# A graph network on one core: GpSimd's look-ups and scatters put ahead of the second norm, VectorE's comparisons put between row additions

## The edit

In GpSimd's step the look-ups (steps 1 to 7) and the scatters now stand between the additions to x and the second norm's rows. VectorE's comparisons from step 2 on stand inside `z_tiles`, ahead of the third and of the fourth tile (places 2 and 3), and run to step 11 instead of step 7. The records are made in step 12 in three parts: ahead of `z_tiles`, ahead of its third tile and ahead of its fourth. The scatters follow in steps 13 to 16, the load for the records moves to the end of step 11, and the hardware loop is gone: all steps are written out.

```diff
-        LOOP_START, LOOP_END = 8, NG - 6
-        COUNTED = {(1, 0): (0, 1, 14), (1, 1): (0, 14, ET), (2, 1): (1, 1, 8), (3, 1): (1, 8, 11), (4, 1): (1, 11, 14),
-                   (5, 1): (1, 14, 16), (6, 1): (1, 16, 18), (7, 1): (1, 18, ET)}
+        LOOP_START = LOOP_END = NG - 8
+        COUNTED = {(1, 0): (0, 1, 14), (1, 1): (0, 14, ET), (2, 2): (1, 1, 4), (2, 3): (1, 4, 7), (3, 2): (1, 7, 8),
+                   (3, 3): (1, 8, 10), (4, 2): (1, 10, 11), (4, 3): (1, 11, 12), (5, 2): (1, 12, 13), (5, 3): (1, 13, 14)}
+        COUNTED.update({(t - 8, 3): (1, t, t + 1) for t in range(14, ET)})
...
-            with eng.Fori(lo, hi) as i:
...
+            def in_gap(place):
+                count_pass(place)
+                if isinstance(s, int) and s == LOOP_END:
+                    dve_records(dve, c, place)
+
             def z_tiles(part, j0):
                 for q in range(2):
                     j = j0 + q
+                    if j0:
+                        in_gap(j)
                     dve.wait_ge(A["xb"], 4 * s + j + 1)
...
             if isinstance(s, int) and s == LOOP_END:
-                dve_records(dve, c)
+                dve_records(dve, c, 0)
...
                     nc.gpsimd.tensor_tensor(Z[par][:, j, :], Z[par][:, j, :], row(R_L0B2), ALU.add).then_inc(A["xb"], 1)
+            if isinstance(s, int) and 1 <= s <= 7:
+                pool_look_up(pool, 6 * s - 6, min(6 * s, 2 * ET))
+            if isinstance(s, int) and s in RECORDS:
+                pool_records(pool, *RECORDS[s])
             if has(s, "B"):
...
-        RECORDS = {LOOP_END + k: (10 * k, 10 * k + 10) for k in range(4)}
+        RECORDS = {LOOP_END + 1 + k: (10 * k, 10 * k + 10) for k in range(4)}
...
                 pool_step(pool, st_, s, par)
-                if isinstance(s, int):
-                    if 1 <= s <= 7:
-                        pool_look_up(pool, 6 * s - 6, min(6 * s, 2 * ET))
-                    if s in RECORDS:
-                        pool_records(pool, *RECORDS[s])
```

More of the change, by code:

```diff
@@ L208, in node_steps @@
                 k = st_.end
-            lo, hi = LOOP_START // 2, LOOP_END // 2
-            with eng.Fori(lo, hi) as i:
[L211 to L218, removed]
             for s in range(LOOP_END, STEPS):
@@ L1145, in sp_records_back, with dve_records, dve_record_ranks @@
                     sp.dma_start(bk[ET:NB, q:q + 1], v[P - 1, :, col:col + 1]).then_inc(rec_back, 16)
-        def dve_records(dve, c):
+        def dve_records(dve, c, part):
+            less_d, eq_d, less_s, eq_s = (found[:, :, :, k] for k in range(4))
+            if part == 0:
+                dve_record_ranks(dve, c, less_d, eq_d, less_s, eq_s)
+            elif part == 2:
+                dve_record_sources(dve, c, less_d, less_s)
+            elif part == 3:
+                dve_record_columns(dve, c, less_s)
+        def dve_record_ranks(dve, c, less_d, eq_d, less_s, eq_s):
             dve.wait_ge(keys_in, 16 * 4)
@@ L1151, in dve_records @@
             dve.wait_ge(looked_up, 16 * 2 * ET)
-            less_d, eq_d, less_s, eq_s = (found[:, :, :, k] for k in range(4))
             nc.vector.tensor_copy(cnts[:, 0, :], eq_d[:, 0, :])
@@ L1160, in dve_records, with dve_record_sources @@
             link(dve, c, nc.vector.tensor_scalar_min(own[:, 0:2, :], own[:, 0:2, :], 1.0))
+        def dve_record_sources(dve, c, less_d, less_s):
             link(dve, c, nc.vector.tensor_scalar_add(own[:, 2, :], v20[:, 2, :], float(E)))
@@ L1170, in dve_records, with dve_record_columns @@
             link(dve, c, nc.vector.tensor_tensor(own[:, 4, :], own[:, 4, :], v20[:, 2, :], ALU.add))
+        def dve_record_columns(dve, c, less_s):
             link(dve, c, nc.vector.tensor_scalar(own[:, 5, :], own[:, 0, :], -float(FAR), float(FAR), ALU.mult,
@@ L2941, in step @@
                     sp.dma_start(w32s[:, :], w32).then_inc(s_w1, 16)
-                if isinstance(s, int) and s == LOOP_END + 3:
+                if isinstance(s, int) and s == LOOP_END + 5:
                     sp_records_back(sp)
@@ L3008, in step @@
                         i.then_inc(wm_rdy, 1)
-                    if s == LOOP_END + 4:
+                    if s == LOOP_END + 6:
                         dve_records_back(dve, c)
```

## The computation

```python
agg = lambda v: segment_sum(v[src], dst) / max(count(dst), 1)
# layer 0
h = relu(agg(x) @ W1_l.T + b1 + x @ W1_r.T)
x = ln(x + agg(h) @ W2_l.T + b2 + h @ W2_r.T)
# layer 1, ten times from out = x; rows are src here, columns dst
out = (x * b + (segment_sum(sup * out[dst], src) + out) * a) / denom
x = ln(x + out)
# layer 2, attention over the edges into a node, then a small feed-forward net
x1 = ln(x + attention(x, src, dst) @ Wo) * ln1_g + ln1_b
x = ln(x + ln(x1 + relu(x1 @ W1 + b1) @ W2 + b2) * ln2_g + ln2_b)
# layer 3: x0 is the first 128 columns of x, v the other 384 as 128 vectors
n1 = sqrt(sum(v * v) / 3)
g = silu([x0, n1] @ W_g1 + b_g1) @ W_g2 + b_g2
self_x = linear([g[:, :128], v * g[:, 128:]])
x = ln(2 * x + linear(segment_sum(messages(x, edges), dst) + self_x))
```

## Where the time went without the edit

| | us |
|---|---|
| median of 3 runs (lowest to highest) | 2782.85 (2775.96 to 2785.2) |
| the profiled execution | 2781.79 |
| its span, first to last instruction | 2780.0 |
| busy in it: PE, DVE, POOL, ACT | 2290.1 (82%), 1806.6 (65%), 1135.8 (41%), 1008.9 (36%) |
| one step of the node phase with no preparation in it (step 12) | 45.4 |

### Profiler output for the unedited kernel

One profiled execution on the slowest core, in us unless ns is written; L12 is line 12 of the kernel. 1 busy time (PEld: TensorE's weight loads), 2 busy tenths in 40 slices (PEclk: granted clock), 3 DMA queues, 4 the chain that ended last, 5 costly groups with the idle time before them and its releaser, 6 DMA issues.

```text
span 2780.0 us, 28864 instructions
## 1 busy us (share of the span) xinstructions
PE 2290.1 (82%) x9582; PEld 1197.5 (43%) x9582; DVE 1806.6 (65%) x3856; ACT 1008.9 (36%) x1735; POOL 1135.8 (41%) x869
## 2 busy tenths in 40 slices
PE   8999999999999689996076766739998898389786
PEld 4455555555555345453031211214444553254465
DVE  7999888888878861445753433544567658557753
ACT  2354545454555432210432322321121132265553
POOL 2766654455675724301645665620210201233222
PEclk9999999999999889998587988869999697599898
DMA  7333443333343435325744645670210202222221
GB/s 245 99 103 105 118 121 120 104 118 108 108 111 104 129 95 167 104 76 165 206 139 134 175 131 155 153 222 10 67 48 27 73 1 74 75 71 69 57 57 53
DMA packets 214547, 298.62 MB, mean 107 GB/s; under 512 B 100006, under 2 KB 100501, under 8 KB 213018
## 3 DMA queue, kind: packets, MB, share of 16 engines
q1 hardware_dynamic: 108186, 213.98, 25.7%
q0 software_dynamic: 106240, 83.12, 12.1%
HBM read 171.66 MB, written 160.65 MB: 120 GB/s over the span
## 4 chain that ended last, share of the span: by engine, by line
PE 56%; DVE 20%; issue 7%; POOL 6%; DMA 5%; ACT 5%; SPq 1%; POOLq 0%; DVEq 0%; ACTq 0%
PE bank L2031 8%; PE bank L320 8%; PE bank L1010 7%; PE bank L304 5%; POOL arena L1624 4%; PE bank L2627 3%; PE bank L296 3%; PE bank L990 2%; PE bank L311 2%; DMA arena<-y_table,ids 2%; DVE st L642 2%; POOL arena L1102 2%; PE bank L312 2%; PE bank L2510 2%; DMA x_table<-arena 2%
## 5 line engine op out<-in xcount | busy, mean ns | idle before, releaser
L1102 POOL DMA_INDIRECT arena<-x_table,idd x120 | 152.0, 1267 | 648.2 <-DVE arena L2297 157.1
L1678 PE MATMUL bank<-arena 125*125 125x512 f32 x360 | 207.5, 709 | 108.6 <-DMA arena<-y_table,ids 103.7
L2031 PE MATMUL bank<-arena 128*125 128x512 f32 x640 | 293.7, 614 | 1.4 <-DVE Md L2251 0.7
L304 PE MATMUL bank<-arena 128*125 128x512 f32 x640 | 285.2, 599 | 8.6 <-DMA ident<-ident_in 8.6
L1624 POOL DMA_INDIRECT arena<-y_table,ids x180 | 229.6, 1276 | 153.1 <-DMA y_table<-arena 101.0
L320 PE MATMUL bank<-arena 128*125 128x512 f32 x640 | 278.5, 593 | 2.1 <-ACT arena L517 1.8
L1852 DVE SCALAR_TENSOR_TENSOR arena<-arena,v,bank 125x512 f32<-125x512 f32 x180 | 134.3, 746 | 188.1 <-PE bank L1678 180.0
L811 POOL TENSOR_TENSOR arena<-arena,rowv 125x512 f32<-125x512 f32 x80 | 99.5, 1278 | 315.4 <-DVE arena L725 201.7
L1018 ACT ACTIVATE arena<-bank 128x500 f32<-128x500 f32 (+1 forms) x210 | 114.6, 589 | 279.3 <-PE bank L962 145.4
L1010 PE MATMUL bank<-arena 128*125 128x512 f32 x480 | 208.8, 593 | 0.0
L1729 ACT ACTIVATE bank<-arena 125x512 f32<-125x512 f32 x180 | 107.6, 600 | 267.5 <-DVE arena L1852 262.4
(11 more groups left out here) (404 smaller groups left out, 4417.4 us busy)
## 6 DMA issues: line engine op xcount, KB each, us to landing
y_table<-arena SPq DMA_DIRECT2D x36, 896.0 KB
p_table<-arena SPq DMA_DIRECT2D x25, 896.0 KB
z_table<-arena SPq DMA_DIRECT2D x25, 896.0 KB
x_table<-arena SPq DMA_DIRECT2D x25, 896.0 KB
arena<-x_cols SPq DMA_DIRECT2D x20, 1000.0 KB, 6.4
arena<-x SPq DMA_DIRECT2D x20, 896.0 KB
out<-arena SPq DMA_DIRECT2D x20, 896.0 KB
x_by_src<-arena SPq DMA_DIRECT2D x5, 896.0 KB
```

Source lines behind the costliest of these rows:

```text
L304: i = nc.tensor.matmul(b[0:P, :], xT[:, k, j * P:(j + 1) * P], W1r[:, k, :], start=k == 0, stop=k == KC - 1)
L1102: nc.gpsimd.indirect_dma_start(out=dst, out_offset=None, in_=table, in_offset=bass.IndirectOffsetOnAxis(ap=idx, axis=0), bounds_check=limi ...
L1678: nc.tensor.matmul(bank[t % RING1][0:P, :], Ss[:, t, :], V1[:, t, :], start=False, stop=True, skip_group_check=True).then_inc(P_sum, 1)
L2031: i = nc.tensor.matmul(b[0:P, :], fT[:, k, j * P:(j + 1) * P], W[:, k, :], start=k == 0, stop=k == KC - 1)
```

## Timing with the edit

The edit saved 0.77% of the run time.

The kernel after takes 2762.8 us (median of 6 runs, 2755.4 to 2769.7) against 2784.0 (6 runs, 2776.0 to 2792.2): a ratio of 0.9923, 95% interval 0.9900 to 0.9945. It is faster by 21 us, and 2762 was forecast.

A forecast was written before the change was run, and what follows sets the result against it. TensorE's own 45.4 us bounds a node step; anything above is its waits or lost clock. Gain 24.6 less 4.5 for the records is 20.1; 2781.8 less 20.1 gives 2762 us, range 2751 to 2774.

The forecast's parts named there:

- Steps 4 to 8 and 14 to 16, gain 24.6: Node phase: with look-ups and scatters behind GpSimd's additions, these steps fall to about 45.4 us, 15.3 plus 9.3 us gained.
- Second norm not late: GpSimd's second norm starts when it did; in step 1, the tight one, under 1 us late, costing nothing.
- Comparisons, load and loop at 0: Comparisons fit VectorE's waits between row additions; the records' load and the written-out loop cost nothing: 0 us each.
- The records, price 4.5: Step 12: records made between row additions, partly beside GpSimd's instructions, lose 4.0 us plus 0.5 for step 13's late start.
- the upper bound of 8: Records' loss in step 12 if one instruction is held through all four GpSimd additions and a lower-clock stretch follows: 8 us.
- Rival A: Records in step 12 fit the waits and hide: gain 24 to 25 us, time 2757; chance 0.16.
- B: Records or additions cost more, with a held instruction, lower-clock stretch and leftovers: gain 10 to 16, time 2769; chance 0.17.
- the rule weighed there: Trainium skill: VectorE and GpSimd share a port lock, held for one whole instruction; by it the records lose 4.0 us.
- The edge phases: After the node phase: untouched, starting earlier as a whole; a change of more than 5 us would make the forecast wrong.
- Rival C: Lower-clock stretches in the edge phases eat the gain, with the records' cost at its worst: 2775 to 2785; chance 0.06.
- Rival D: Look-ups and scatters, now beside VectorE's squares, delay them as additions did: slower, 2795 us; chance 0.03.

## Looking back

### Why the prediction was right

- **Steps 4 to 8 and 14 to 16, gain 24.6.** Right, to 0.1 us a step, and GpSimd's order by itself does it, for the look-ups' steps as for the scatters' (steps 15 to 17 of that kernel: 45.5). The mechanism is seen at each link: additions before the step's start, squares 1.85, root's wait 2.6.
- **Second norm not late.** Right where it was said to be tight (step 1: GpSimd still waits 0.60 us). But the next tight place was step 3, with 6.20 us left, which the prediction passed over; the doubled look-ups found it.
- **Comparisons, load and loop at 0.** Right for the loop. For the comparisons the steps that hold them agree, and in the kernel with them alone step 19 came 4 us beyond the range expected, by steps that hold none.
- **The records, price 4.5.** Step 12 was 49.8 and 48.7 us in the two profiles (48 to 50 had been said), step 13 was 47.4 and 46.1 (near 46). The pieces came out nearly as worked out: parts of 2.5, 8.3 and 1.9 us against 2.6, 8.4 and 1.8. That is 12.7 against 5.0 of VectorE's waits, 7.7 late; TensorE waited 2.7 of it instead of 4.0, so it bore 5.0 and not 3.8: that term was mis-sized. In the first profile a lower-clock stretch came on top (1.6 and 1.9), and steps 12 and 13 cost 6.2 in all; in the second none did, and they cost 3.9: 2.7 and 0.5 of waiting in steps 12 and 13 (48.70 less 45.99, 46.10 less 45.62), and 0.7 by which TensorE's own work there was longer than 90.9. So 4.5 stands between, and the upper bound of 8 had rightly been kept for such a stretch. Rival A (they hide) falls, and B (8.6 us or more lost) falls by these steps. No instruction was held through four additions: the rule weighed there, one instruction each, is what these rows show.
- **The edge phases.** The prediction said that a change over 5 us there would make it wrong. The first profile has 7.3, the second 3.4, from the same program: the bound was too tight for one execution. Nothing shows that the change caused it. The node phase gave 18.2 and 18.6 us of the 20.1 forecast; the rest of the 21 between the medians came from elsewhere, so that the median fell within 1 us of 2762 is luck. Rival C falls by the median.
- **Rival D.** It falls: squares of 1.85 to 1.89 us beside look-ups and scatters in every step, and of 1.85 with twelve look-ups.

What the prediction did not see is that step 14 of before was cheap because of the order that it replaced. It took the 46.5 us there as a property of the records; they were the records with GpSimd made to stand still. The runs hold all four cases of the records' step: with the scatters ahead of the additions 46.5 us whole and 45.5 in three parts, with the additions ahead 52.4 and 51.7 whole, 49.8 and 48.7 in three parts.

### What to carry to other kernels

When work is moved on one engine, ask whom its old place kept apart: a queue that waits for a producer also shelters that producer from everything behind it. Small VectorE work goes where GpSimd waits or issues DMAs, not beside its additions; a glance at both timelines together finds such a place, and one early enough cost nothing here. And read the slack of a gap in its tightest step, not in a typical one.

### What the runs showed of the hardware that was not expected

A row of small VectorE instructions beside a row of GpSimd additions goes at GpSimd's pace, one for each of them (seven of 0.9 to 1.2 us where 0.18 is their own time), the last ending 30 ns after GpSimd's. Why the squares and L649 of before waited through all four additions, and each of these seven through one, no run tells. Indirect DMAs issued by GpSimd did nothing of the kind to the squares.

One more thing turns up in the profiles of before, after and all other kernels here. Counted from the start, GpSimd's fortieth indirect DMA waits 2.3 to 5.5 us and its eightieth 2.5 to 7.4, for no cause that the profile names, while the others of a block follow 0.3 us behind one another. It goes by the count and not by the place in the block: the fortieth is the last of four, the eightieth the last of ten or of thirteen (6.77 and 7.39 us), and with the look-ups doubled the fortieth, now the fourth of twelve, waits 2.53 and the seventy-ninth 4.19, in place of the eightieth. The eightieth in the kernel after, tenth of its block:

```profile
731.53 1.20 POOL L1120 DMA_INDIRECT records_by_src<-Md  x1 [2.55 <-issue]
```

So ten scatters to a step don't avoid the wait; they leave room for it, since GpSimd then still waits 6.2 us for the first norm's rows. In before the fortieth waited 5.35 us, which is how four look-ups in step 7 pushed the additions of step 8 as far as six push the others'.
